# Both fp16 parts of a quantised tile written straight from the rounded values, in eight pieces each

## The diff under test

`dequantise` and its semaphore are dropped. `high` and `low` read `qb` and apply the scale `down`, one column of it for each block of 128 columns, so each becomes eight instructions of 128x128. The waits that named the dropped semaphore now name `q_done` or `lo_done`.

```diff
@@ GpSimd
-            def dequantise(t):
-                r = t.place % R2
-                pool.wait_ge(q_done, count(t))
-                pool.tensor_tensor(blocks(xv[:, r, :]), blocks(qb[:, r, :]), wide(down[:, r, :]), ALU.mult).then_inc(xd_done, 1)
...
             def slot(k, live):
                 if live(1):
                     gather(k.plus(1))
-                if live(-1):
-                    dequantise(k.plus(-1))
                 if live(0):
                     rstd_x1(k)
@@ ScalarE, centre
-                wait_past(act, lo_done, t.plus(-R2))
+                wait_past(act, q_done, t.plus(-R2))
@@ ScalarE, high
-                act.wait_ge(xd_done, count(t))
+                act.wait_ge(q_done, count(t))
                 wait_past(act, lo_done, t.plus(-R2))
...
-                act.activation(hr[:, r, :], xv[:, r, :], ACT.Copy).then_inc(hi_done, 1)
+                for f in range(KB):
+                    fs = slice(f * P, (f + 1) * P)
+                    ins = act.activation(hr[:, r, fs], qb[:, r, fs], ACT.Copy, scale=down[:, r, f:f + 1])
+                ins.then_inc(hi_done, 1)
@@ VectorE, rounded
-                wait_past(dve, xd_done, t.plus(-R2))
+                wait_past(dve, lo_done, t.plus(-R2))
@@ VectorE, low
-                dve.tensor_tensor(lr[:, r, :], xv[:, r, :], hr[:, r, :], ALU.subtract).then_inc(lo_done, 1)
+                for f in range(KB):
+                    fs = slice(f * P, (f + 1) * P)
+                    ins = dve.scalar_tensor_tensor(out=lr[:, r, fs], in0=qb[:, r, fs], scalar=down[:, r, f:f + 1],
+                                                   in1=hr[:, r, fs], op0=ALU.mult, op1=ALU.subtract)
+                ins.then_inc(lo_done, 1)
```

More of the change, by code:

```diff
@@ L262, in flamingo_block @@
         q_done = sem("q_done")
-        xd_done = sem("xd_done")
         turn_allowed = sem("turn_allowed")
@@ L527, in _ @@
             w_rounded(7)
-            dequantise(first(0))
             rstd_x(first(3))
```

## The program it belongs to

```python
def _per_token_dequant(x):
    xv = x.reshape(m, n // BLK, BLK)                      # BLK = 128
    amax = jnp.clip(jnp.max(jnp.abs(xv), axis=2, keepdims=True), AMAX_EPS, None)
    q = (xv * (FP8_MAX / amax)).astype(jnp.float8_e4m3fn).astype(jnp.float32)
    return (q * (amax / FP8_MAX)).reshape(m, n)
...
x = x + jnp.tanh(g_xattn[0]) * _L0_xattn_ref(_layernorm(x), ctx_2048, ...)
xd = _per_token_dequant(_layernorm(x).reshape(-1, IN))
wd = _per_block_dequant(weight)
x = x + jnp.tanh(g_ffn[0]) * jnp.matmul(xd, wd.T).astype(jnp.bfloat16)   # x: (4, 1024, 1024) f32
```

## Where the time went without the edit

| what | value |
|---|---|
| time of the profiled execution | 500.84 us |
| its span in the trace | 499.0 us |
| TensorE matmul busy | 439.8 us (88%) |
| VectorE busy | 432.0 us (87%) |
| ScalarE busy | 339.4 us (68%) |
| GpSimd busy | 233.8 us (47%) |
| `dequantise`, L487, GpSimd | 32 x 1893 ns |
| `high`, L639, ScalarE | 32 x 1057 ns; 49.1 us idle before them, released by L487 |
| `low`, L1140, VectorE | 32 x 1218 ns |

### One profiled run, no edit

One profiled execution on the slowest core, in us unless ns is written; L12 is line 12 of the kernel. 1 busy time (PEld: TensorE's weight loads), 2 busy tenths in 40 slices (PEclk: granted clock), 3 DMA queues, 4 the chain that ended last, 5 costly groups with the idle time before them and its releaser, 6 DMA issues.

```text
span 499.0 us, 8381 instructions
## 1 busy us (share of the span) xinstructions
PE 439.8 (88%) x2516; PEld 235.9 (47%) x2516; DVE 432.0 (87%) x809; ACT 339.4 (68%) x727; POOL 233.8 (47%) x199
## 2 busy tenths in 40 slices
PE   1856136598999999999999999999999999999996
PEld 1345125244555555555555555555555555554442
DVE  4799999579998989999999999989999999998641
ACT  1748495557777777777777777777777777776721
POOL 6596774044444444444444444444444444444110
PEclk9969556598999999999999999999999999999999
DMA  8941220738778787777777777777777777665432
GB/s 288 409 167 47 81 85 1 210 96 222 212 215 209 210 203 215 213 210 210 210 210 210 210 210 210 210 202 215 214 210 207 211 211 208 171 162 167 112 91 84
DMA packets 89558, 92.79 MB, mean 186 GB/s; under 512 B 70908, under 2 KB 70916, under 8 KB 89540
## 3 DMA queue, kind: packets, MB, share of 16 engines
q1 hardware_dynamic: 79184, 58.73, 43.8%
q0 software_dynamic: 9216, 33.56, 21.5%
q10 hardware_dynamic: 1140, 0.28, 0.3%
HBM read 59.00 MB, written 16.78 MB: 152 GB/s over the span
## 4 chain that ended last, share of the span: by engine, by line
PE 69%; DVE 13%; issue 8%; DMA 4%; ACT 3%; POOL 2%; DVEq 1%; POOLq 0%; SPq 0%; ACTq 0%
PE psF L884 56%; PE psS L859 5%; PE psX L760 5%; DVE late L1087 2%; DMA w_rows<-in_L_ffn_weight 2%; DMA out_x<-late 1%; DVE ec L1003 1%; DMA late<-w_rows 1%; DVE w_amax L965 1%; DVE ec L1006 1%; POOL xve L487 1%; PE psT L867 1%; DVE late L1145 1%; DVE wt L1017 1%; PE psF L819 1%
## 5 line engine op out<-in xcount | busy, mean ns | idle before, releaser
L884 PE MATMUL psF<-wt,late 128*128 128x512 f16 x1536 | 350.4, 383 | 7.5 <-DMA late<-w_rows 7.3
L884 PEld LDWEIGHTS psF<-wt,late 128*128 128x128 f16 x1536 | 149.0, 99 | 178.1 <-issue 10.3
L472 POOL DMA_INDIRECT picked<-in_ctx,idx x64 | 89.2, 1394 | 172.8 <-issue 134.5
L647 ACT ACTIVATE ob<-psF,pow 128x512 bf16<-128x512 f32 x64 | 43.9, 685 | 59.1 <-PE psF L884 59.1
L487 POOL TENSOR_TENSOR xve<-qb,down 128x1024 f32<-128x1024 bf16 x32 | 60.6, 1893 | 45.7 <-DVE qb L1131 45.7
L552 ACT ACTIVATE xve<-xve,up 128x128 f32<-128x128 f32 x256 | 78.0, 390 | 0.8 <-DVE up L1114 0.7
L639 ACT ACTIVATE w_rows<-xve 128x1024 f16<-128x1024 f32 x32 | 33.8, 1057 | 49.1 <-POOL xve L487 49.1
L1087 DVE SCALAR_TENSOR_TENSOR late<-picked,prob,xs 128x1024 f32<-128x1024 f32 x32 | 46.1, 1439 | 5.4 <-DMA out_x<-late 5.2
L1145 DVE SCALAR_TENSOR_TENSOR late<-ob,gates,late 128x1024 f32<-128x1024 bf16 x31 | 40.0, 1291 | 2.8 <-ACT ob L647 2.8
L606 ACT ACTIVATE xve<-late,sum 128x1024 f32<-128x1024 f32 x32 | 36.9, 1154 | 7.8 <-DVE late L1087 7.8
L582 ACT ACTIVATE xt<-psX 128x512 f32<-128x512 f32 x64 | 34.7, 593 | 10.5 <-PE psX L760 10.5
(11 more groups left out here) (92 smaller groups left out, 397.0 us busy)
## 6 DMA issues: line engine op xcount, KB each, us to landing
xs<-in_x SPq DMA_DIRECT2D x32, 512.0 KB, 3.4
out_x<-late SPq DMA_DIRECT2D x31, 512.0 KB, 4.7
w_rows<-in_L_ffn_weight SPq DMA_DIRECT2D x8, 512.0 KB, 11.9
late<-in_L_xattn_W_q SPq DMA_DIRECT2D x4, 1024.0 KB, 13.1
picked<-in_ctx,idx POOLq DMA_INDIRECT x64, 5.2
late<-w_rows SPq DMA_TRANSPOSE x64, 3.0
out_x<-late SPq DMA_DIRECT2D x2, 256.0 KB, 2.0
r_rows<-in_L_xattn_desc_router ACTq DMA_DIRECT2D x1, 256.0 KB, 7.2
```

Of the source, the lines that this page charges most:

```text
L472: pool.indirect_dma_start(picked[:, r, j, :], None, ctx_sets.rearrange("b n d -> (b n) d"), bass.IndirectOffsetOnAxis(idx8[:, r, j:j + 1], 0),
L647: act.activation(ob[:, r, h * HALF:(h + 1) * HALF], psF[h][:], ACT.Copy, scale=pow2[:, h:h + 1]).then_inc(ob_done, 1)
L884: mm = pe.matmul(psF[h][:], part[:, r, k, :], wt[:, w, k, h * HALF:(h + 1) * HALF], start=(i == 0), stop=(i == STEPS - 1))
```

## Timing with the edit

Change in run time: +3.1%.

The changed kernel takes 516.24 us (median of four runs, 515.44 to 517.75) where the kernel before takes 501.07 us beside it: a ratio of 1.0309, 95% interval 1.0279 to 1.0340. It is slower by 15.2 us.

What follows compares the result with a forecast made beforehand. TensorE was taken to set the steady pace, with VectorE almost as full and taking over after the change. 10 to 13 us lost in steady tiles less 2 to 3 us regained gave 8 us more: 510 us, range 501 to 518.

Steps and rivals of the forecast that it cites:

- VectorE is nearly full and falls behind by 0.4 to 0.5 us a tile, 10 to 13 us in 26 tiles: Steady part: VectorE's low part adds 0.9 to 1.0 us a tile, less 0.35 to 0.5 us of waits; VectorE sets the pace.
- An eighth costs about 0.26 us: VectorE's low part: 0.14 us start plus about 0.125 us for 128 elements; eight take 2.1 us against 1.14 us.
- ScalarE's longer high part nearly fits: ScalarE's high part: from 1.06 us to 2.43 us; its wait of about 1.1 us a tile nearly takes the added 1.4 us.
- Dropping GpSimd's operation buys nothing in the steady part: Steady part: removing GpSimd's 1.89 us operation alone gains nothing, as GpSimd is not on the chain of waits.
- TensorE then waits for the transposed low part: Steady part: with VectorE setting the pace, TensorE waits for the transposed low part; no separate size given.
- The start and the last tiles give back 2 to 3 us: Start and last tiles: shorter path from rounding to high part, and reciprocal root no longer queued behind GpSimd, regain 2 to 3 us.
- The way to no slowdown, under 0.2 us an eighth: VectorE's low part: with all operands 16 bits wide, eight add under 0.5 us, waits absorb them, 500 us; same 0.14.

## Review

### Why the prediction was right on the direction and short on the size

The main cause of the 15.2 us is that VectorE's low part, the fp16 remainder of a tile, went from one instruction to eight. That holds VectorE for 2.10 us a tile instead of 1.14 us and lifts its own work for a tile from 11.95 us to about 12.9 us, past the 12.53 us that TensorE needs. With VectorE's low part alone in eight pieces the kernel took 517.69 us; with ScalarE's high part alone in eight pieces 500.6 us; with the whole change but the low part in one instruction, the first block's scale for all eight, 500.22 us; the kernel before ran at 500.06 us beside them.

- *VectorE is nearly full and falls behind by 0.4 to 0.5 us a tile, 10 to 13 us in 26 tiles.* Right. It was priced at 0.9 to 1.0 us more work a tile and measured 0.96 us; TensorE's 26 steady slots, a tile each, grew by 10.5 us, 0.40 us a slot. VectorE's room was a little larger than the 0.35 to 0.5 us that the prediction took from its waits: 11.95 us of own work against 12.53 us are 0.58 us. And 0.9 to 1.0 us less 0.35 to 0.5 us makes 0.4 to 0.65 us, not 0.4 to 0.5 us, so that the measured 0.40 us fell inside is in part luck.
- *An eighth costs about 0.26 us.* Right: 2.10 us / 8 = 0.2625 us. Four pieces of 256 columns took 0.395 us each, so 128 columns cost 0.13 us, and what every instruction adds to its columns is another 0.13 us. The prediction had 0.125 and 0.14 us, two small misses that cancel. The Trainium skill, "Vector Engine (DVE) Microarchitecture Reference", section 5.2, gives 1.0417 ns per column plus about 75 ns per instruction after overlap, measured there on streams of 32-bit integers. The whole low part before agrees with it (1024 columns, estimate 1.14 us; measured 1.14 us), the eighths do not (estimate 0.21 us each). By the page's figures alone eight eighths would take 1.67 us (an estimate) and VectorE 12.48 us a tile, under TensorE's 12.53 us, so here the measurement decides. The difference fits the scale that is read from a column: with one, the whole low part held VectorE for 1.19 us instead of 1.14 us, and two other instructions of this kind over 1024 columns, one with a fixed number and one with a column, hold it for 1.14 and 1.20 us.
- *ScalarE's longer high part nearly fits.* Right: alone it changed nothing (ratio 1.0006, interval 0.9985 to 1.0027). It starts once VectorE has rounded instead of after GpSimd: the wait ahead of it, 10.0 us in eight tiles before, is gone, and ScalarE's 1.38 us more a tile (2.44 for 1.06 us) took its place.
- *Dropping GpSimd's operation buys nothing in the steady part.* Right: the change with the low part in one instruction shows no gain (ratio 1.0021, interval 0.9994 to 1.0048).
- *TensorE then waits for the transposed low part.* Wrong in the steady slots. There it waited 10.0 us in all for ScalarE's copy of the transposed tile (`xt`), ahead of the matmuls that make the scores. That copy is queued behind ScalarE's scaling, which waits for VectorE's scales. With VectorE's low part alone in eight pieces this wait was 7.4 us, though ScalarE had no more work than before the change. What the profile names as the end of a wait is here the last link, not the cause.
- *The start and the last tiles give back 2 to 3 us.* This is the step that failed, and most of why 8 us were forecast (10 to 13 us less 2 to 3 us) and 15.2 us measured: against the kernel before nothing came back, and the last tiles lost 3.9 us, which with 0.7 us at the start and the 10.5 us of the steady slots makes 15.1 us. The shorter path to the high part was credited without asking whether TensorE waits there. In the kernel before, TensorE runs its last 204 matmuls in one piece of 44.72 us, and in the runs without a loss they took 44.19 us, so there was at most 0.5 us to gain. At the start the changed kernel's steady slots begin at 118.92 us; those of the three runs without a loss begin at 117.42, 118.83 and 119.41 us, so that the 0.7 us is no more than the scatter between them.

  The last tiles lost for two reasons. VectorE comes to them late: with eight pieces in all but the last three tiles (513.29 us) TensorE waited 1.06 and 0.64 us there, against the 1.08, 0.44 and 0.31 us of the changed kernel. And eight pieces in the last three tiles alone (502.91 us) made it wait 1.34 us, where the changed kernel has 1.90 us, for one transposed low part that landed late: after 4.81 and 4.80 us instead of about 3.05 us, its last packets behind a 16 KB packet of an instruction queue. With 3.05 us the part would have been there 0.46 us before TensorE needed it in the run with eight pieces in the last three tiles alone, and 0.11 us after that in the changed kernel. So the same delay costs 0.56 us more where VectorE is late as well, and the two reasons together cost more (4.4 us) than the two alone (2.0 and 1.5 us); the other 0.3 us stay open. No run took the packet away, so its part in the delay is read from the traces alone. The shorter path did save something once TensorE waited there: with the low part in eight pieces and GpSimd still in the path, the same last stretch took 56.18 us instead of 54.85 us.
- *The way to no slowdown, under 0.2 us an eighth.* It did not come: the 16-bit operands won nothing, as the same operation in one instruction over 1024 columns shows with 1.19 us. But its logic, that waits absorb a small addition, is what the low part in four pieces shows: 0.44 us more work on VectorE a tile, 500.12 us, no loss.

### What to carry to other kernels

When two engines are nearly full, compare each one's own work for a tile, read where nothing holds it back, with the pace of the other: here an addition cost nothing up to that gap (0.44 us of 0.58 us) and the excess in every tile beyond it (0.40 us of 0.96 us). Cutting one VectorE instruction into pieces for a scale of its own is priced by the number of instructions, as the columns stay the same; here four fitted and eight did not. Credit a shorter path only where the engine that ends the stage waits at its end, and follow a named releaser back until an engine is reached that waits for nothing.

### What the runs showed of the hardware

A VectorE instruction with a scale column held the engine for 1.19 us at 1024 columns, 0.395 us at 256 and 0.2625 us at 128: its columns at about 1.04 ns each (0.395 less 0.2625 us for 128 more columns) and 0.12 to 0.13 us on top, where the low part without such a column had 1.14 us at 1024. ScalarE's eighths started about 0.29 us apart (0.39 us each, eight in 2.44 us), against 1.06 us for the whole. GpSimd's 1.89 us operation did not slow VectorE beside it: VectorE's reduction of the tile takes 1.210 us in the steady part of both kernels, with that operation running over most of it before the change and gone after it. The transfers that transpose a low part landed 3.0 us after their issue in the changed kernel (median of 32). In the last tiles of three runs one took 4.66 to 4.81 us, each with its last packets behind a 16 KB packet of an instruction queue that took 0.93 us.
